# First batch's keys ahead of its values, a third buffer for x, the second gate block in a place of its own, and the last output tile on three engines

## The edit

The first batch does its four key jobs ahead of its values, and the weights arrive in that order; `x` gets a third buffer `xa2nd`, with the order of the first two batches on VectorE and ScalarE rewritten around it. In the last batch two values jobs stand behind the keys, the very last one behind the last sum of squares. Gate block 1 gets a place that the output projection doesn't read and is loaded ahead of the projection's end; it and the low-rank factors are issued behind the residual of the third token tile. For the down product's last quarter, VectorE takes the statistics straight from PSUM and computes the shift; the last tile's scaled sum is split in four pieces of 512 columns over VectorE, ScalarE and GpSimd.

```diff
+    xa.append(at(R0 + 79872, "xa2nd", [128, D], F32))
-    xs = [at(KV0 + 16384 * (4 + i) + 6144, f"xs{i}", [128, D], F32) for i in range(2)]
-    xbuf = lambda t: xs[t - 2] if t in (2, 3) else xa[t % 2]
+    xs = at(KV0 + 16384 * 4 + 6144, "xs", [128, D], F32)
+    xbuf = lambda t: xs if t == 3 else xa[t if t < 3 else (t - 1) % 3]
-    WGU = [GAP0, R0, R0 + 8192, R0 + 16384]
+    WGU = [GAP0, R0 + 79488, R0, R0 + 8192]
...
# sync: loads of x
-                s.wait_ge(xn_done, t - 1 if t >= 6 else t - 3)
+                s.wait_ge(xn_done, t - 2 if t >= 7 else t - 3)
             if t == 4:
-                s.wait_ge(wk_in[0], 16)
+                s.wait_ge(wv_in[2], 16)
...
# gpsimd: loads of weights
+        for j in range(NKV):
+            g.dma_start(out=wk_sb[:, j * D:(j + 1) * D], in_=wk_r[j]).then_inc(wk_in[j], 16)
         for c in range(4):
             g.dma_start(out=cat(wv_sb[:, c * 4 * KV:(c + 1) * 4 * KV], 4), ...
-        for j in range(NKV):
-            g.dma_start(out=wk_sb[:, j * D:(j + 1) * D], in_=wk_r[j]).then_inc(wk_in[j], 16)
...
+        g.wait_ge(x2c_done, 12)
         g.dma_start(out=vbg_sb[:, :], in_=vbg).then_inc(lora_in, 16)
...
+        gate_up(1)
         g.wait_ge(wo_done, 4 * NMY)
-        for n in range(1, 4):
+        for n in range(2, 4):
             gate_up(n)
...
# tensor: first batch
+            if b == 0:
+                x_transposes(1)
+                x_transposes(2)
+                x_transposes(3)
+                job(0)
+                for k in range(1, NKV):
+                    job(k)
+                    squares_sum(k - 1)
+                v_mm(0)
+                squares_sum(3)
+                v_mm(1)
+                v_mm(2)
+                x_transposes(4)
+                v_mm(3)
+                continue
...
# tensor: last batch (b == NB - 1)
-            v_mm(t + 3)
+            v_mm(t + 2 if b == NB - 1 else t + 3)
             squares_sum(i + 3)
+        v_mm(NALL - 1)
...
# vector: first two batches
         x_stats(1)
+        x_stats(2)
         xT_out(0)
+        x_stats(3)
         xT_out(1)
-        x_stats(2)
-        x_stats(3)
+        xT_out(2)
+        xT_out(3)
...
+            if b == 1:
+                xT_out(5)
+                x_stats(7)
+                xT_out(6)
+                x_stats(8)
+                xT_out(7)
+                x_stats(9)
+                x_stats(10)
+                scale(4)
+                scale(5)
+                xT_out(8)
+                x_stats(11)
+                xT_out(9)
+                scale(6)
                 continue
...
# vector: the last tile's sum
+        v.wait_ge(q_done, NQ * NMY)
+        shift_scale(q, ops[q][:, :]).then_inc(d_shift, 1)
+        v.wait_ge(x2_in[q % 3], 16 * (q // 3 + 1))
+        v.wait_ge(d_shift, 1)
+        v.tensor_scalar(x2q(3), x2q(3), 1.0, ln3[b][:, 5:6], ALU.mult, ALU.add).then_inc(dve_seq, dv.up())
+        v.wait_ge(dve_seq, dv.n)
+        v.scalar_tensor_tensor(x2q(3), ops[q][:, :], ln3[b][:, 3:4], x2q(3),
+                               ALU.mult, ALU.add).then_inc(out_done, 1)
+        for c in range(1, 3):
+            v.wait_ge(scaled_done, c + 1)
+            v.tensor_tensor(x2q(c), x2q(c), scd[:, c * 512:(c + 1) * 512], ALU.add).then_inc(out_done, 1)
...
# scalar: three scaled pieces; gpsimd adds piece 0, stored from scalar's queue
+        for c in range(3):
+            a.activation(scd[:, c * 512:(c + 1) * 512], ffn_sb[:, q * D + c * 512: q * D + (c + 1) * 512], AF.Identity,
+                         scale=ln3[b][:, 3:4], bias=ln3[b][:, 5:6]).then_inc(scaled_done, 1)
+        a.wait_ge(outg_done, 1)
+        a.dma_start(out=out[q * 128:(q + 1) * 128, 0:512], in_=x2r[q % 3][:, 0:512]).then_inc(outg_stored, 16)
```

More of the change, by code:

```diff
@@ L180, in build @@
     x2r = [at(a, f"x2r{i}", [128, D], F32) for i, a in enumerate((L0 + 28160, L0 + 36352, GAP0))]
+    scd = at(R0 + 79488, "scd", [128, 3 * 512], F32)
     aC = ExitStack()
@@ L243, in build @@
     x2_in = [sem(f"x2_in{i}") for i in range(3)]
-    d_var, d_neg, d_rstd, out_done, out_stored = sem("d_var"), sem("d_neg"), sem("d_rstd"), sem("out_done"), sem("out_stored")
+    d_var, d_rstd, out_done, out_stored = sem("d_var"), sem("d_rstd"), sem("out_done"), sem("out_stored")
+    d_shift = sem("d_shift")
+    scaled_done, outg_done, outg_stored = sem("scaled_done"), sem("outg_done"), sem("outg_stored")
     dve_seq = sem("dve_seq")
@@ L371, in sync @@
             s.dma_start(out=x2r[q][:, :], in_=out[q * 128:(q + 1) * 128, :]).then_inc(x2_in[q], 16)
-        for q in range(NMY):
+        for q in range(NMY - 1):
             for hf in range(2):
@@ L379, in sync @@
                 s.dma_start(out=x2r[q % 3][:, :], in_=out[(q + 3) * 128:(q + 4) * 128, :]).then_inc(x2_in[q % 3], 16)
-        s.wait_ge(out_stored, 32 * NMY)
+        q = NMY - 1
+        for n, c in enumerate((3, 1, 2)):
+            s.wait_ge(out_done, 2 * q + n + 1)
+            s.dma_start(out=out[q * 128:(q + 1) * 128, c * 512:(c + 1) * 512],
+                        in_=x2r[q % 3][:, c * 512:(c + 1) * 512]).then_inc(out_stored, 16)
+        s.wait_ge(out_stored, 32 * q + 48)
+        s.wait_ge(outg_stored, 16)
     def gpsimd(g):
+        for j in range(NKV):
+            g.dma_start(out=wk_sb[:, j * D:(j + 1) * D], in_=wk_r[j]).then_inc(wk_in[j], 16)
         for c in range(4):
             g.dma_start(out=cat(wv_sb[:, c * 4 * KV:(c + 1) * 4 * KV], 4), in_=rows(wvT)[:, 4 * c:4 * c + 4, :]).then_inc(wv_in[c], 16)
-        for j in range(NKV):
-            g.dma_start(out=wk_sb[:, j * D:(j + 1) * D], in_=wk_r[j]).then_inc(wk_in[j], 16)
         for h in range(NH):
             if h < 8:
-                g.wait_ge(xn_done, 7 + h)
+                g.wait_ge(xn_done, 9 + h)
             else:
@@ L436, in gpsimd @@
             down(n)
+        q = NMY - 1
+        x2 = x2r[q % 3][:, 0:512]
+        g.wait_ge(x2_in[q % 3], 16 * (q // 3 + 1))
+        g.wait_ge(scaled_done, 1)
+        g.tensor_tensor(x2, x2, scd[:, 0:512], ALU.add).then_inc(outg_done, 1)
     def vector(v):
@@ L512, in vector @@
             if b == 0:
-                xT_out(2)
-                xT_out(3)
+                scale(0)
+                scale(1)
+                scale(2)
+                scale(3)
                 x_stats(4)
-                scale(0)
                 x_stats(5)
-                scale(1)
+                xT_out(4)
                 x_stats(6)
-                xT_out(4)
-                scale(2)
+                continue
+            if b == 1:
+                xT_out(5)
                 x_stats(7)
+                xT_out(6)
[9 more added lines that the diff above has]
+                scale(6)
                 continue
@@ L554, in vector @@
                 continue
-            if b != 4:
+            if b != 4 and b != NB - 1:
                 xT_out(t + 1)
@@ L568, in vector @@
             xT_out(t + 4)
-            if b == 1:
+            if b == NB - 2:
                 xT_out(t + 5)
@@ L725, in vector @@
         v.tensor_tensor(t2s_sb[:, :], t2_ps[:, :], tgu_sb[:, 2 * TPC:3 * TPC], ALU.mult).then_inc(t2s_done, 1)
-        for j in range(NQ):
+        for j in range(NQ - 1):
             for q in range(NMY):
-                b = q % 2
                 v.wait_ge(ffn_done, j * NMY + q + 1)
@@ L733, in vector, with shift_scale @@
                            ffn_sb[:, q * D + j * 512: q * D + (j + 1) * 512]).then_inc(fst_done, 1)
[L734 to L746, removed]
+        def shift_scale(q, src):
+            b = q % 2
+            v.bn_stats(bst3[:, q * 24 + 18:q * 24 + 24], src).then_inc(fst_done, 1)
+            v.wait_ge(fst_done, (NQ - 1) * NMY + q + 1)
+            v.bn_aggr(ln3[b][:, 0:2], bst3[:, q * 24:(q + 1) * 24]).then_inc(d_var, 1)
+            v.wait_ge(d_var, q + 1)
+            v.tensor_scalar(ln3[b][:, 4:5], ln3[b][:, 0:1], -1.0, None, ALU.mult).then_inc(dve_seq, dv.up())
+            v.wait_ge(dve_seq, dv.n)
+            v.wait_ge(d_rstd, q + 1)
+            return v.scalar_tensor_tensor(ln3[b][:, 5:6], ln3[b][:, 4:5], ln3[b][:, 3:4], nshift[:, q:q + 1], ALU.mult, ALU.add)
@@ new lines, in vector @@
+        for q in range(NMY - 1):
+            b = q % 2
+            v.wait_ge(q_done, (NQ - 1) * NMY + q + 1)
+            shift_scale(q, ops[q][:, :]).then_inc(dve_seq, dv.up())
+            v.wait_ge(x2_in[q % 3], 16 * (q // 3 + 1))
+            v.wait_ge(dve_seq, dv.n)
+            v.wait_ge(ffn_done, (NQ - 1) * NMY + q + 1)
+            for hf in range(2):
+                x2 = x2r[q % 3][:, hf * 1024:(hf + 1) * 1024]
+                v.tensor_scalar(x2, x2, 1.0, ln3[b][:, 5:6], ALU.mult, ALU.add).then_inc(dve_seq, dv.up())
+                v.wait_ge(dve_seq, dv.n)
+                v.scalar_tensor_tensor(x2, ffn_sb[:, q * D + hf * 1024: q * D + (hf + 1) * 1024], ln3[b][:, 3:4],
+                                       x2, ALU.mult, ALU.add).then_inc(out_done, 1)
@@ new lines, in vector @@
+        q = NMY - 1
+        b = q % 2
```

(78 more changed lines are left out.)

## The program it belongs to

```python
x = x + layernorm(attn(layernorm(x)))    # x: 8192 x 2048; 16 query heads, 4 key/value heads of 128
x = x + layernorm(ffn(layernorm(x)))
# attn: k = rms_norm(xn @ Wk.T); q = rms_norm(xn @ Wq.T); v = xn @ Wv.T; softmax(q k^T / sqrt(128)) v,
#       less its projection on the own v; then @ Wo.T
# ffn:  gate = x@W_gate + low-rank terms (shared and top 2 of 8 experts, weights from x@W_router)
#       out  = (silu(gate) * up) @ W_down + low-rank terms;  inner width 5504
```

## Where the time went without the edit

| | |
|---|---|
| time, median of 3 runs | 2796.15 us (2795.41 to 2796.35) |
| profiled execution, its time / span of its slowest core | 2797.97 us / 2796.4 us |
| spans of the 8 cores | 2782.4 to 2796.4 us |
| TensorE busy | 2724.2 us (97%) |
| ScalarE / VectorE / GpSimd busy | 1458.6 (52%) / 1371.6 (49%) / 105.8 us (4%) |

### Its profile

The page is one execution under the profiler, slowest core; times in us unless marked ns, Lnnn a source line. Parts: engine busy times, 40 slices in busy tenths (PEclk is TensorE's granted clock), DMA queues, the critical chain, the costliest instruction groups (busy, mean ns, idle before and its releaser), DMA issues.

```text
span 2796.4 us, 40004 instructions; the slowest of 8 cores (2782.4 to 2796.4 us)
## 1 busy us (share of the span) xinstructions
PE 2724.2 (97%) x14010; PEld 1210.1 (43%) x14010; DVE 1371.6 (49%) x1759; ACT 1458.6 (52%) x1551; POOL 105.8 (4%) x179
## 2 busy tenths in 40 slices
PE   5999999999999999999999999999999999999998
PEld 2444454444333333333333334444444444444443
DVE  3551455553788888888888885620000000000015
ACT  3665566665999999999999993320000000000011
POOL 0000000000000000000000000000000000011100
PEclk9999999999999999999999999999999999999999
DMA  7643333331001122312212116454343343359435
GB/s 181 159 126 78 114 128 130 127 133 61 19 13 17 20 28 28 39 28 32 29 30 28 43 11 101 149 106 83 69 76 63 74 74 62 61 97 133 74 51 196
DMA packets 100193, 214.66 MB, mean 77 GB/s; under 512 B 35272, under 2 KB 64456, under 8 KB 88464
## 3 DMA queue, kind: packets, MB, share of 16 engines
q0 software_dynamic: 50272, 91.91, 20.7%
q1 hardware_dynamic: 49440, 120.14, 14.7%
q10 hardware_dynamic: 288, 0.04, 0.0%
HBM read 281.62 MB, written 22.35 MB: 109 GB/s over the span
## 4 chain that ended last, share of the span: by engine, by line
PE 88%; DMA 5%; DVE 3%; ACT 2%; issue 2%; POOL 0%; DVEq 0%; ACTq 0%; SPq 0%; POOLq 0%
PE S_ps L1135 16%; PE yT_ps L1092 15%; PE opb L1260 11%; PE gu L1231 11%; PE gu L1243 10%; PE kq_ps L1009 9%; PE v_ps L982 6%; PE cps L1199 2%; PE dn_ps L1110 2%; PE tp_ps L965 2%; DMA xa<-x_my 2%; DMA wk_sb<-wk_r 1%; DVE bst L448 1%; PE ssq_ps L1016 1%; PE gu L1247 1%
## 5 line engine op out<-in xcount | busy, mean ns | idle before, releaser
L879 ACT ACTIVATE P_sb<-S_ps 128x1536 bf16<-128x1536 f32 (+1 forms) x683 | 933.8, 1474 | 58.8 <-PE S_ps L1135 55.8
L624 DVE TENSOR_TENSOR pacc_sb<-P_sb,pacc_sb 128x1536 f32<-128x1536 bf16 x320 | 562.4, 1757 | 65.8 <-ACT P_sb L879 44.4
L1135 PE MATMUL S_ps<-qth,KV_sb 128*128 128x512 bf16 x2048 | 553.1, 378 | 3.4 <-DVE KV_sb L482 2.0
L1092 PE MATMUL yT_ps<-P_sb,KV_sb 128*128 128x512 bf16 x2048 | 553.3, 379 | 0.2
L936 ACT ACTIVATE hid<-gu 128x512 bf16<-128x512 f32 x86 | 51.3, 597 | 574.5 <-PE gu L1248 574.5
L722 DVE TENSOR_TENSOR hid<-hid,gu 128x512 bf16<-128x512 bf16 x86 | 59.1, 687 | 579.1 <-ACT hid L936 579.1
L1231 PE MATMUL gu<-xn2T,wg_sb 128*128 128x512 bf16 x1376 | 312.1, 380 | 3.8 <-DMA wu_sb<-wu_r 3.8
L1243 PE MATMUL gu<-xn2T,wu_sb 128*128 128x512 bf16 x1376 | 311.0, 379 | 0.0
L1092 PEld LDWEIGHTS yT_ps<-P_sb,KV_sb 128*128 128x128 bf16 x2048 | 199.5, 97 | 243.0 <-issue 1.1
L1260 PE MATMUL opb<-wdq_sb,hid 128*128 128x512 bf16 x1376 | 302.4, 379 | 0.0
L1135 PEld LDWEIGHTS S_ps<-qth,KV_sb 128*128 128x128 bf16 x2048 | 164.3, 97 | 310.3 <-issue 194.4
(11 more groups left out here) (129 smaller groups left out, 1963.3 us busy)
## 6 DMA issues: line engine op xcount, KB each, us to landing
xa<-x_my SPq DMA_DIRECT2D x70, 1024.0 KB, 6.1
wg_sb<-wg_r POOLq DMA_DIRECT2D x43, 512.0 KB, 5.2
wu_sb<-wu_r POOLq DMA_DIRECT2D x43, 512.0 KB, 7.2
wdq_sb<-wd POOLq DMA_DIRECT2D x40, 512.0 KB, 8.7
KV_sb<-wq_r POOLq DMA_DIRECT2D x16, 512.0 KB, 7.3
rdn_sb<-rdd SPq DMA_DIRECT2D x32, 256.0 KB, 5.1
wo_sb<-woT POOLq DMA_DIRECT2D x16, 512.0 KB, 6.0
out<-xa SPq DMA_DIRECT2D x8, 1024.0 KB, 6.3
```

The costliest lines, as they stand in the source:

```text
L624: v.tensor_tensor(pacc_sb[:, :], P[:, :], pacc_sb[:, :], ALU.add).then_inc(pacc_done, 1)
L879: a.activation(P_sb[X % 8][:, 0:n], S_ps[X % 2][:, 0:n], AF.Exp).then_inc(e_done, 1)
L1092: mm = te.matmul(yT_ps[:, :], KVh[:, u // (2 * NKV), NT + kt * 128:NT + (kt + 1) * 128], P_sb[X % 8][:, (T % 3) * 512:(T % 3 + 1) * 512], ...
L1135: mm = te.matmul(S_ps[i % 2][:, (T % 3) * 512:(T % 3 + 1) * 512], KVh[:, h // NKV, kt * 128:(kt + 1) * 128], qth[h % 2][:, qb * 512:(qb + ...
```

## Expected

TensorE, busy for 97% of the span, was taken to set the time, leaving 72.2 us of standstill to win from. Gains of 11 + 2 + 4.5 + 2.3 = 19.8 us gave 2776.4 us, range 2767 to 2787.

## Timing with the edit

Change in run time: -0.5%.

The kernel takes 2781.66 us (median of 4 runs, 2781.0 to 2782.34), against 2795.79 us before (also 4 runs): ratio 0.995, 95% interval 0.9934 to 0.9965, or 14.1 us less. The forecast was 2776.4 us in 2767 to 2787. Of the four places where it saw a gain, one gave all of it, two about half to two thirds, one nothing.

A forecast was written before the change was run, and what follows sets the result against it.

The forecast's parts named there:

- four places where it saw a gain: Start 11 us, handover to attention 2 us, gate 4.5 us and end 2.3 us, 19.8 us in all.
- the start: First two batches: keys first lets the second batch's keys begin near 80 us, not 90.59; 11 us gained.
- the gate: Gate products: block 1 arrives early, so a 3.8 us wait and about 1 us of slowed products go; 4.5 us taken.
- the change can only give back time in which TensorE stands still: Whole kernel: TensorE is busy 97% of the span, so gains come only from its 72.2 us of standing still.
- the 12.0 us of waits for scales: Between tile 3's normalising and the second batch's keys: TensorE stops for sums of squares, 12.0 us, longest 4.7.
- the moment of the first key job: First batch: the four key jobs can begin at about 33 us, once all four tiles are transposed.
- 47 us from there to the second batch's keys: From about 33 us: 11 jobs of 3.62 us, about 5 us transposes and sums, 2 us lower clock; ends near 80.
- The 2 us hoped for from the third buffer: Between 100 and 180 us: TensorE's waits of 2 and 3 us shrink with a third buffer, for 2 us more.
- The handover to attention: Last batch before attention: the last values job covers a TensorE wait of 2.0 us.
- The end: After the last product: 7.35 us becomes 5 without the copy and with the sum split, for 2.3 us.
- The fear of a slower kernel: Start: weights' order starves tiles 4 to 6 of x, TensorE waits past 90.59 us; about 2802 us, slower at 0.02.

## Review

### Why the prediction was right, and what in its sum was not

**The main cause is the start.** With the old start put back, and the gate block and the last tile left as changed, the kernel took 0.9974 of the time before instead of 0.995: half of the 14.1 us, 7 us, is the start's. The second batch's first key job began at 90.3 us before and at 83.2 us after (median of the cores), and the lead is still 7.4 us in attention. The forecast's range held because no piece came out as a loss and the gate gave all that was forecast; the other pieces were forecast too large.

What held TensorE up in the old start was the turns that VectorE and ScalarE took. VectorE's timeline before (core 7):

```profile
57.30 0.69 DVE L482 TENSOR_TENSOR KV_sb<-kq_ps,rr_sb 128x512 bf16<-128x512 f32 x1 [5.91 <-ACT rr_sb L802]
57.90 2.46 DVE L448 BATCH_NORM_STATS2 bst<-xa 128x6 f32<-128x512 f32 x4
...
65.87 0.69 DVE L482 TENSOR_TENSOR KV_sb<-kq_ps,rr_sb 128x512 bf16<-128x512 f32 x1 [4.88 <-ACT rr_sb L802]
...
74.44 0.69 DVE L482 TENSOR_TENSOR KV_sb<-kq_ps,rr_sb 128x512 bf16<-128x512 f32 x1 [3.50 <-ACT rr_sb L802]
```

and after (core 2):

```profile
48.92 0.69 DVE L500 TENSOR_TENSOR KV_sb<-kq_ps,rr_sb 128x512 bf16<-128x512 f32 x1 [11.42 <-ACT rr_sb L863]
...
52.96 0.69 DVE L500 TENSOR_TENSOR KV_sb<-kq_ps,rr_sb 128x512 bf16<-128x512 f32 x1 [3.34 <-ACT rr_sb L863]
...
56.32 0.69 DVE L500 TENSOR_TENSOR KV_sb<-kq_ps,rr_sb 128x512 bf16<-128x512 f32 x1 [2.67 <-ACT rr_sb L863]
...
59.93 0.69 DVE L500 TENSOR_TENSOR KV_sb<-kq_ps,rr_sb 128x512 bf16<-128x512 f32 x1 [2.92 <-ACT rr_sb L863]
60.54 2.46 DVE L466 BATCH_NORM_STATS2 bst<-xa 128x6 f32<-128x512 f32 x4
```

Before, a tile's statistics stand between two scales, ScalarE normalises that tile before it squares the next key job's output, and a round takes 8.6 us where a key job takes 3.62. After, the scales follow TensorE at 3.4 to 4.0 us, and the tiles come behind them, while TensorE has three values jobs to do that ask for only one copy each.

Part of what the start gave back was never idle time. The prediction held that the change can only give back time in which TensorE stands still. On core 7 before, the waits of 2.8 and 4.7 us are followed by products slower than the 3.62 us that the same job takes elsewhere, with a granted clock of 0.72 from 55 to 61 us and 0.68 from 75 to 82 us:

```profile
55.61 5.30 PE L1009 MATMUL kq_ps<-xnT_sb,wk_sb 128*128 128x512 bf16 x16
...
77.37 4.69 PE L982 MATMUL v_ps<-wv_sb,xnT_sb 128*128 128x512 bf16 x16
```

With the transposes between them (1.91 us instead of 1.06) that is some 3.8 us that count as busy. And the 12.0 us of waits for scales that the prediction placed in the start are those of the whole span; between tile 3's normalising and the second batch's keys they were 6.0 us on that core, beside 2.8 us for ScalarE's squares and 2.1 us for a weight load.

**The gain takes three parts together.** One kernel had only the third buffer, two left out one part each. With a third buffer in the old order the scales stayed 8.6 us apart and the second batch's first key job at 88.5 us. With two buffers in the new order it came at 86.8 us, since tile 6 could load only when tile 4 was normalised, and 6.1 us were lost by attention. With the new scales and three buffers but values first it came at 88.9 us, since TensorE waited 8.55 us for tile 4 with nothing left to do. In us by attention, against the kernel with the old start, the new order with two buffers gave 1.8, the third buffer alone 3.3, new scales and third buffer with values first 1.7, and all three together 7.9.

**The forecast for the start was 11 us; it measured 7.1.** The step that failed is the moment of the first key job. The prediction said 33 us, because tile 3 was normalised at 32.8 us before. But tile 3's transposes and VectorE's copies come behind its normalising: after the change that is from 34.6 to 38.0 us, 3.4 us that the sum left out. And tile 3 was normalised 1.8 us later than before: its statistics began at 28.4 us, with the landing of its load, and before at 26.6 us, when VectorE was free. The rest of the estimate held: 47 us from there to the second batch's keys were forecast, and it was 45.8 us (median of the cores).

The landing itself moved by 6 us, and what moved it is the new order of the weights. Before, tile 3's load landed at 22.4 us (median of the cores), well ahead of its statistics. In all four kernels whose weights arrive in the order wv, wk (those of the values first) it landed at 20.2 to 22.8 us on every core, in all four with wk ahead at 25.8 to 29.7. The kernel after with values and wv first again is among the former: its load took 19.3 us from the issue to the landing (core 7), with wk ahead 25.9 us (core 2):

```profile
xs<-x_my SPq DMA_DIRECT2D x1, 1024.0 KB, 19.3
...
xs<-x_my SPq DMA_DIRECT2D x1, 1024.0 KB, 25.9
```

So the order that lets the keys come first also delays the tile that they wait for. Loads of x and of weights were under way together in both orders, with the DMA engines' share at 0.86 and 1.10 after and 0.85 and 1.10 before in the first two stretches of 20 us. The Trainium skill, "Trainium Kernel Development and Optimization", section Key Constraints, says that DMAs issued from SyncE, ScalarE and GpSimd all run on the same 16 DMA engines and interleave; the trace agrees, as tile 3's load took 25.9 us among the weights' loads and the median load to `xa` in the first 130 us took 7.2 us. Sharing alone doesn't explain the 6 us, since both orders share; why wk ahead is worse for x stays open, and a later start of the weights wasn't tried.

The new wait of 9.9 us for VectorE's copy of tile 0 looks like the culprit and is not: with the copies put ahead of the statistics that wait was gone, and the first key job began at 36.4 us instead of 36.6 to 36.7.

**The 2 us hoped for from the third buffer behind the second batch's keys** measured 1.0 us: from there to the query jobs it took 93.2 us before and 92.3 us after.

**The handover to attention was forecast at 2 us and gave 0.1.** A values job moved behind the last sum of squares was to cover a wait for the last key scale. From the first key job of the last batch but one to the fifth group of scores it took 57.6 us before and after (57.64 and 57.57). Before, TensorE waited there 2.0 us for the last key scale, 0.4 us for an earlier one and 0.4 us for the first exponentials. After, the 2.0 us are gone, but the same stretch shows

```profile
PE S_ps L1239 <- ACT P_sb L954: 1.0, 1, 1.0
PE tp_ps L1053 <- ACT xn L834: 0.7, 1, 0.7
PE ssq_ps L1104 <- DVE KV_sb L500: 0.4, 1, 0.4
PE tp_ps L1053 <- DVE xnT_sb L485: 0.2, 1, 0.2
```

2.4 us in place of 2.8. Each of the last tiles is transposed one values job earlier than before, when ScalarE doesn't have it yet, and the scores run up to the first exponentials sooner. The step that failed is that a wait covered by other work counts as gained without asking what that work was covering.

**The gate was forecast at 4.5 us and is right.** The stage took 654.3 to 659.2 us by core before and 654.0 us on every core after. On the slowest core the wait of 3.8 us and 1.3 us of slower products behind it (4.89 us instead of 3.62) are 5.1 of the 5.2 us. The median core gains only 2.6 us; the kernel's time is the slowest core's. With the gate block alone put back to its old place and time four runs took 2783.7 to 2784.0 us, 3.5 us above the one run on the same chip with the gate as changed, and the stage took 654.0 to 659.8 us by core again.

**The end was forecast at 2.3 us and gave 1.2** (10.4 us before from the last product to the end, 9.2 after, median of the cores). The chain of engines was shortened by 1.65 us, 7.35 to 5.7, and not by 2.3: ScalarE's three pieces of 512 columns go one behind the other in 2.23 us, and VectorE's last two sums wait for the second piece and then follow each other. Some of that is lost again between the last sum and the end of the span: from 2776.69 to 2780.3 us it takes 3.6 us, before 3.0 us. Why that part is longer was not taken apart, and no kernel had the end alone put back: the 1.2 us are read from the two traces.

So 11, 2, 4.5 and 2.3 us became 7.1, 0.1, 2.6 to 5.2 and 1.2, and 19.8 became 14.1. The pieces add up to 11.0 to 13.6 us. The rest isn't explained: on the slowest cores attention and projection together were 3.9 us shorter, but the cores of one kernel differ among themselves by as much, so that part is luck as far as is known. Without it the time would be some 2782 to 2785 us, still inside the range. The fear of a slower kernel, that tiles 4 to 6 starve behind the weights, came true only in small: TensorE waited 1.9 us for tile 4, and with two buffers the second batch lost 3.6 us to it.

### What to carry to other kernels

When jobs are put in a new order, ask which of them need the other engines and which don't, and what the new order of their loads does to every other load: here the values jobs, which ask for one copy each, pay when they stand behind the key jobs, because they cover the next tiles' statistics, and only if a buffer lets those tiles be loaded by then. Follow the last input of the first job through every engine up to that job, not only to the engine that shows it as ready. And before a wait is booked as gained, look up what the work that will cover it is covering now.

### What the runs showed of the hardware that was not expected

A short wait of TensorE costs more than its length. In the output projection of the kernel after, core 2 waits 2.74 us for a normalised tile, and the product behind it takes 5.30 us instead of 3.62, with a granted clock of 0.72 from 1710.5 to 1716.5 us, after 1.00 up to the wait's end (part of the stretch at 1.2 GHz, the rest at 2.4): 2.74 and 1.68 are 4.4 us in all, and the stage takes 129.1 us there against 124.5 us on the core that doesn't wait. The 1.3 us behind the gate block's wait are of the same kind. Behind the first key job of the kernel before the clock fell twice after such waits, and in the kernel after not at all; the windows (us, TensorE busy and count, weight loads, VectorE, ScalarE, GpSimd, granted clock, DMA share, GB/s) are of before,

```profile
55.00:61.00 6.00, 5.63 (x19) 2.22 (x20) 3.49 (x7) 2.14 (x5) 0.00 (x0) 0.72 0.50 175
...
75.00:82.00 7.00, 6.72 (x35) 3.85 (x36) 6.70 (x14) 4.14 (x6) 0.27 (x1) 0.68 0.85 222
82.00:90.50 8.50, 8.50 (x65) 4.82 (x63) 5.60 (x11) 4.08 (x6) 0.78 (x2) 1.00 0.85 182
```

and of after:

```profile
47.00:84.00 37.00, 34.88 (x207) 17.75 (x210) 23.74 (x46) 23.45 (x37) 0.00 (x0) 1.00 0.48 164
```

The Trainium skill, "TensorE: Matmul & The Clock Gate", section "Part 1: The HAM clock gate", says that the throttled state is the default and activity releases it; the trace agrees: behind the waits the granted clock was 0.72 and 0.68, and with TensorE at work it was 1.00 from 82 to 90.5 us.

The projection took 124.5 to 125.3 us on all cores of the kernel with the old start, and 129.0 to 129.2 us on three cores of the kernel after, whose code is the same there. What decides whether a core meets that wait stays open.
